# Expert blocks with three up banks, downs three groups behind, and one copy for the results of two groups

### What is the reference?

```python
def ffn(x):                      # B, S, 128; 8 real and 4 zero experts
    logits = einsum('btd,ed->bte', x, gate_w) + expert_bias
    topk_logits, topk_idx = top_k(logits, 2)
    w = softmax(topk_logits) spread over the 12 experts
    h = silu(einsum('btd,efd->btef', x, w1))        # 128 -> 256
    y = einsum('btef,edf->bted', h, w2)             # 256 -> 128
    return einsum('bte,bted->btd', w[..., :8], y) + sum(w[..., 8:]) * x

x = x + 0.5 * ffn(layernorm(x))
x = x + attention(layernorm(x))  # 16 heads of 8, scores + lambda * band prior
x = x + 0.5 * ffn(layernorm(x))
```

### What does the change do?

The up product gets a third PSUM bank (bank 6, which attention uses for its projections), so that up of group n waits for the Silu of group n - 3 instead of n - 2. Down of a group is issued after the up that comes three groups later, instead of two. The results of two neighbouring groups go to the two halves of one bank, and ScalarE copies both with one instruction of 512 columns; the last group of a segment is copied alone where the count is odd. SyncE issues a store two steps later in its loop. In the second expert block, the first sequence's projections move from bank 6 to bank 7, and three waits guard the shared banks.

```diff
-            AHEAD = RX + 3
+            AHEAD = RX + 5
...
-        U, Y, GR, TF = (0, 1), (2, 3), 4, 7
+        U, Y, GR, TF = (0, 1, 6), (2, 3), 4, 7
...
+        BEHIND = 3
+
+        def up_bank(q, g):
+
+            return U[(g + (groups[8] if q == 9 else 0)) % 3]
+
+        def cols_bank(b):
+
+            return M[0] if b else M[1]
...
             def up(q, g, e):
...
-                wait(pe, C["hi_ready"], n - 1)
+                wait(pe, C["hi_ready"], n - 2)
...
-                    o = banks[:, U[n % 2], bass.ts(c, GS)]
+                    o = banks[:, up_bank(q, g), bass.ts(c, GS)]
...
             def down(q, g, e):
                 n = G0[q] + g
                 wait(pe, C["lo_ready"], n + 1)
-                wait(pe, C["y_ready"], n - 1)
+                m = E0[q] + g
+                if g % 2 == 0:
+                    wait(pe, C["y_ready"], n - 2 if g else n - 1)
...
-                        o = banks[:, Y[n % 2], bass.ts(j, P)]
+                        o = banks[:, Y[m // 2 % 2], bass.ts(2 * (m % 2) + j, P)]
...
             def experts(q, nxt=None, b=None, held=None):
-                for g in range(ng + 2):
+                for g in range(ng + BEHIND):
...
-                    if 2 <= g < ng + 2:
-                        down(q, g - 2, held.pop(g - 2))
+                    if g >= BEHIND:
+                        down(q, g - BEHIND, held.pop(g - BEHIND))
...
             def banks_back(q, nxt=None):
 
+                if q == 1:
+                    pe.wait_ge(A["kq_ready"], 1)
...
-                        pe.wait_ge(A["exp_done"], 16 * b + 15 + G0[then] % 2)
+                        pe.wait_ge(A["exp_done"], 16 * b + 15)
                         up(then, 0, held[0])
...
+            pe.wait_ge(A["x_added"], NBATCH)
             experts(8, 9)
...
             def take_y(q, g):
                 n = G0[q] + g
+                m = E0[q] + g
+                if g % 2 == 0 and g + 1 < groups[q]:
+                    return
+                both = g % 2 + 1
                 wait(act, C["down_done"], n + 1)
-                m = E0[q] + g
                 wait(act, y_out[m // 2 % (RY // 2)], 16 * (m // RY))
-                act.activation(y_rows[:, m % RY].rearrange("p j d -> p (j d)"), banks[:, Y[n % 2], 0:GS],
-                               ACT.Copy).then_inc(C["y_ready"], 1)
+                first = m - g % 2
+                act.activation(y_rows[:, first % RY:first % RY + both].rearrange("p a j d -> p (a j d)"),
+                               banks[:, Y[m // 2 % 2], 0:both * GS], ACT.Copy).then_inc(C["y_ready"], both)
...
             def experts(q, nxt=None, zero=()):
-                for g in range(ng + 2):
+                for g in range(ng + BEHIND + 1):
                     if g < ng:
                         silu(q, g)
...
-                    if 2 <= g < ng + 2:
-                        take_y(q, g - 2)
+                    if g > BEHIND:
+                        take_y(q, g - BEHIND - 1)
```

More of the change, by code:

```diff
@@ L594, in turn_tokens_of @@
                 for t in range(KT):
-                    mm = pe.transpose(banks[:, M[0], bass.ts(t, P)], a_xn[:, t, :], ident_f[:])
+                    mm = pe.transpose(banks[:, cols_bank(b), bass.ts(t, P)], a_xn[:, t, :], ident_f[:])
                 mm.then_inc(A["xn_turned"], 1)
@@ L601, in project @@
                 for which, w_hi, w_lo in ((0, wq_hi, wq_lo), (1, wk_hi, wk_lo)):
-                    o = banks[:, M[0], bass.ts(which, L)]
+                    o = banks[:, cols_bank(b), bass.ts(which, L)]
                     pe.matmul(o, w_hi[:], a_xt_hi[:], start=True, stop=False)
@@ L836, in silu @@
                 wait(act, C["lo_ready"], n - 2)
-                u = by_parity(banks[:, U[n % 2], :], True)
+                u = by_parity(banks[:, up_bank(q, g), :], True)
                 act.activation(by_parity(h_f[:, n % 3, :]), u, ACT.Silu)
@@ L883, in token_cols_of @@
                 wait(act, A["v_done"], b)
-                act.activation(a_xt_hi[:], banks[:, M[0], 0:L], ACT.Copy).then_inc(A["xt_hi_ready"], 1)
+                act.activation(a_xt_hi[:], banks[:, cols_bank(b), 0:L], ACT.Copy).then_inc(A["xt_hi_ready"], 1)
             def high_part(b):
@@ L890, in high_part @@
                 for which in range(2):
-                    i = act.activation(kq_hi[:, which, :], banks[:, M[0], bass.ts(which, L)], ACT.Identity,
+                    i = act.activation(kq_hi[:, which, :], banks[:, cols_bank(b), bass.ts(which, L)], ACT.Identity,
                                        bias=bias_col[:, which:which + 1])
@@ L1504, in token_low @@
                 wait(dve, A["xt_hi_ready"], b + 1)
-                dve.tensor_tensor(a_xt_lo[:], banks[:, M[0], 0:L], a_xt_hi[:], ALU.subtract).then_inc(A["xt_ready"], 1)
+                dve.tensor_tensor(a_xt_lo[:], banks[:, cols_bank(b), 0:L], a_xt_hi[:], ALU.subtract).then_inc(A["xt_ready"], 1)
             def low_part_of(b):
@@ L1510, in low_part_of @@
                 for which in range(2):
-                    i = dve.scalar_tensor_tensor(kq_lo[:, which, :], banks[:, M[0], bass.ts(which, L)],
+                    i = dve.scalar_tensor_tensor(kq_lo[:, which, :], banks[:, cols_bank(b), bass.ts(which, L)],
                                                  bias_col[:, which:which + 1], kq_hi[:, which, :], ALU.add, ALU.subtract)
```

### What does the profiler show before the change?

How to read it: one execution, slowest core, us unless ns; L and a number is a source line. 1 busy time by engine, 2 the same in 40 slices (tenths; PEclk the granted TensorE clock), 3 DMA queues, 4 the chain that set the end, 5 groups by cost and what they waited for, 6 DMA issues and landing times.

```text
span 1114.7 us, 37278 instructions
## 1 busy us (share of the span) xinstructions
PE 897.8 (81%) x13558; PEld 607.3 (54%) x13558; DVE 901.9 (81%) x2405; ACT 716.1 (64%) x1486; POOL 635.0 (57%) x699
## 2 busy tenths in 40 slices
PE   2286759889899988998989889999889898886750
PEld 1175624468555576557655765555674454764640
DVE  5778868997899888995699879999979988864824
ACT  2075647577866678668756787666778566685640
POOL 2746775542555565556554655555474554667775
PEclk9999859999999999999999999999999999998975
DMA  8754454255222364228422662122571234636755
GB/s 270 229 117 112 103 166 130 63 101 156 65 66 61 81 136 121 68 64 171 136 68 64 132 147 65 57 62 62 109 189 48 67 90 85 145 110 129 182 124 142
DMA packets 219022, 125.26 MB, mean 112 GB/s; under 512 B 119872, under 2 KB 209069, under 8 KB 218592
## 3 DMA queue, kind: packets, MB, share of 16 engines
q1 hardware_dynamic: 202464, 93.99, 33.3%
q0 software_dynamic: 16384, 28.89, 10.4%
HBM read 36.25 MB, written 65.31 MB: 91 GB/s over the span
## 4 chain that ended last, share of the span: by engine, by line
DVE 36%; PE 34%; issue 14%; ACT 7%; POOL 4%; DMA 4%; SPq 1%; DVEq 0%; POOLq 0%; ACTq 0%
DVE row_max L1478 14%; PE banks L645 6%; DVE h_lo L1339 5%; PE banks L674 4%; PE banks L620 3%; ACT probs L912 2%; PE banks L477 2%; PE banks L612 2%; PE banks L534 2%; PE banks L519 2%; POOL xg L985 2%; PE banks L536 2%; PE banks L686 2%; PE banks L521 2%; PE banks L520 2%
## 5 line engine op out<-in xcount | busy, mean ns | idle before, releaser
L912 ACT ACTIVATE probs<-banks 128x512 f32<-128x512 f32 x512 | 278.3, 597 | 173.7 <-PE banks L645 172.4
L985 POOL DMA_INDIRECT xg<-xs,slots x256 | 262.9, 1027 | 215.8 <-PE banks L645 104.2
L999 POOL DMA_INDIRECT big<-yg,slots x256 | 258.6, 1010 | 162.2 <-PE banks L645 75.0
L1478 DVE TENSOR_REDUCE row_max<-banks 128x2 f32<-128x512 f32 x512 | 328.6, 684 | 22.3 <-PE banks L645 18.4
L1339 DVE TENSOR_TENSOR h_lo<-h_f,h_hi 128x512 bf16<-128x512 f32 x198 | 134.8, 687 | 87.6 <-ACT h_hi L840 84.3
L674 PE MATMUL banks<-probs,v_op 128*32 128x256 f32 x2048 | 179.6, 382 | 5.8 <-ACT ot_sb L905 3.4
L838 ACT ACTIVATE h_f<-banks 128x512 f32<-128x512 f32 x198 | 119.1, 601 | 94.4 <-PE banks L521 93.4
L534 PE MATMUL banks<-w_all,h_hi 128*128 x792 | 149.5, 222 | 32.9 <-DVE h_lo L1339 28.9
L645 PE MATMUL banks<-band_parts,thirds 96*32 96x296 bf16 (+2 forms) x4096 | 173.3, 276 | 0.0
L612 PE MATMUL banks<-k_op,q_in 32*128 32x256 bf16 x1024 | 144.1, 279 | 24.0 <-DVE row_max L1478 17.7
L519 PE MATMUL banks<-x_cols,w_all 128*128 128x256 bf16 x396 | 111.8, 282 | 52.6 <-DMA x_cols<-xg 41.1
(11 more groups left out here) (173 smaller groups left out, 1621.0 us busy)
## 6 DMA issues: line engine op xcount, KB each, us to landing
yg<-y_rows SPq DMA_DIRECT2D x94, 256.0 KB
q_in<-kq_kept SPq DMA_DIRECT2D x96, 64.0 KB
k_op<-kq_kept SPq DMA_DIRECT2D x96, 64.0 KB
xg<-zeros SPq DMA_DIRECT2D x2, 2944.0 KB
xg<-xs,slots POOLq DMA_INDIRECT x256
big<-yg,slots POOLq DMA_INDIRECT x256, 2.8
kq_kept<-kq_hi SPq DMA_DIRECT2D x32, 128.0 KB
kq_kept<-kq_lo SPq DMA_DIRECT2D x32, 128.0 KB
```

The source lines that it names most:

```text
L912: act.activation(probs[:, q % 2, u % 4, :], banks[:, ST[u % 2], :], ACT.Exp).then_inc(A["exp_done"], 1)
L985: pool.indirect_dma_start(xg[q], bass.IndirectOffsetOnAxis(slots[:, q % 4, c, t:t + 1], 0), xs[:, q % 2, t, :], None, bounds_check=CAP[q] ...
L999: pool.indirect_dma_start(y_back[:, i, c, :], None, yg[q], bass.IndirectOffsetOnAxis(slots[:, q % 4, c, t:t + 1], 0)).then_inc(gathered[i] ...
L1478: dve.tensor_reduce(row_max[:, gp, :, qt, j], banks[:, MX[(16 * b + v) % 3], :].rearrange("p (k c) -> p k c", k=2), AX.X, ALU.max).then_in ...
```

### What were the times without the change?

| | before |
|---|---|
| median of 3 runs | 1119.26 us (1119.1 to 1119.53) |
| profiled execution, own time | 1116.65 us |
| its span | 1114.7 us |
| PE busy | 897.8 us (81%) |
| DVE busy | 901.9 us (81%) |
| ACT busy | 716.1 us (64%) |
| POOL busy | 635.0 us (57%) |
| chain that ended last | DVE 36%, PE 34%, issue 14%, ACT 7%, POOL 4%, DMA 4% |

### What was predicted before the run?

Without routing TensorE and ScalarE were both nearly full; with routing no engine was, VectorE and TensorE making each other wait in bursts. Sum: 1119.3 - 12 - 1.5 + 3 = about 1109 us, range 1099 to 1118 us.

### Did it help?

Run time stayed within half a per cent, up by 0.23%.

| | before | after |
|---|---|---|
| median | 1118.71 us (40 runs) | 1120.83 us (40 runs) |
| lowest to highest | 1114.71 to 1122.01 | 1116.63 to 1128.78 |
| profiled execution, own time | 1116.65 us | 1125.76 us |
| its span | 1114.7 us | 1123.6 us |

The ratio of the change to the kernel before is 1.0023, with a 95% interval of 1.0014 to 1.0033: slower by 0.14 to 0.33%. The two profiled executions lie 9 us apart, the medians only 2.1 us, so one trace's total must not be read as the size of the effect. The traces are used here for the place and the kind of a loss, the repeated runs for its size.

What follows compares the result with a forecast made beforehand.

Steps and rivals of the forecast that it cites:

- The gain that was forecast: Expert blocks: a third to a half of down's 28.9 us waiting for h_lo goes, 10 to 14 us.
- ScalarE's term: ScalarE in the expert blocks: joint copies save 22 us of its time, only 1 to 2 us on the path.
- the term for what stands against the gain: Expert blocks: later last copies, one more drain step in each of ten segments and added banks' waits cost 2 to 4 us.
- the way to the slower side that the prediction named: Routed blocks: VectorE limits, slack buys nothing, later results and drain cost 0.4 us a segment or more: 1123 us; slower 0.09.

### Why the prediction of 1109 us was wrong

The forecast was a gain of 10 us, with a range of 1099 to 1118 us; the change came out 0.23% slower (1.0014 to 1.0033), at 1120.83 us against 1118.71.

**The main cause** is a counter that the change makes late for an engine outside of the expert chain. GpSimd paces its scatters and gathers beside an expert block by the count of copied results, y_ready. With downs one group later and results copied in pairs, that count comes two to three steps of ScalarE's loop later. GpSimd waited for it for 83.1 us instead of 54.3 (47.0 + 36.1 against 36.3 + 18.0), norms the first sequences of attention later, and TensorE, whose order is fixed, stood for 11.5 us instead of 0.9 at the transposes of these norms. With GpSimd's pace put on a count that comes as early as before, and nothing else changed, the kernel took 1111.44 us, ratio 0.9953 (0.9936 to 0.9970), 0.70% under the change as made. The same edit in the kernel before gave 0.9990 (0.9978 to 1.0003), so it is no gain of its own.

**A second cause** is the ring of six result slots. At the end of the block without routing the last copy waited 2.33 us for a store, which was issued about 1 us late behind other moves in SyncE's queue and then took 3.9 us. TensorE sat idle for 2.62 us, and soon behind that its granted clock fell from 1.00 to 0.50 (2.4 to 1.2 GHz) for some 7 us. The stretch took 2.0 us more than before, and 2.0 us less with eight slots, where the clock stayed at 1.00. With eight slots and the pace put back the kernel took 1109.59 us, ratio 0.9912 (0.9897 to 0.9927). With eight slots alone it took 1118.3 us, ratio 1.0005 (0.9991 to 1.0019). Eight slots in the kernel before were not run.

**The gain that was forecast exists.** The prediction counted a third to a half of the 28.9 us of waits for h_lo, 10 to 14 us. Those waits fell to 7.1 us, the four routed blocks in the middle gained 0.9 to 1.8 us each (5.4 us together). With the pace alone repaired the whole program gains 0.47%, 5.3 us of 1118.7, and with the slots too 0.88%, 9.8 us, close to the 10 us of the forecast. The term was about right in size if eight slots would give nothing to the kernel before. Not all that leaves the waits for h_lo is gained: TensorE's waits for xn grew from 21.5 to 35.0 us, 13.5 us of the 21.8 that went, presumably since VectorE's bursts stay and TensorE only meets them elsewhere.

**ScalarE's term had the right spacing, but the 1 to 2 us that it was to give are not seen.** From start to start a joint copy takes 0.48 us, as assumed. Undoing the joint copy, with the deeper order kept, made the kernel faster than the change as made: 1114.71 us, ratio 0.9971 (0.9956 to 0.9987). The time saved on ScalarE brought a later signal with it. What the joint copy gives once GpSimd's pace is repaired was not run.

**The step that failed** is the term for what stands against the gain: "the last copy of a pair comes a group later, the drain of each of the ten segments has one more step, ... 2 to 4 us in all". It priced the delay only where the expert chain itself ends. The delay also acts in the middle of every block, on each wait for the count. GpSimd's pace was worth 0.70% (7.8 us), and with the slots the two repairs gave back 1.0023 - 0.9912 = 1.1%, 12.4 us, where 3 us were set down for all costs together. The waits of the kernel before showed the reader of that count: GpSimd waited for y_rows 49 times, 54.3 us. The prediction does not name GpSimd, which was busy for 57% of the span. Over the whole span it has room, but at two places it is on the path: in the second block, where TensorE waits for its norm, and from 985 us to the end, where its moves follow each other every 1.3 us (95 instructions from 985 us on in the kernel before, start to start). The profile's spans of 1.0 us for one move leave out the gap. (The Trainium skill, "Perfetto Trace Analysis", section GPSIMD Engine Instruction, advises to read GpSimd by this spacing; here the two differ by nearly a quarter.) Of the way to the slower side that the prediction named, one half is refuted: slack does buy something, since the routed blocks gain and the repaired kernels are faster. The other half, that the later results cost, was right, but it was priced at 0.4 us a segment and not where the cost lay. The granted clock, which the prediction does not mention, moved too (below).

**What the lateness does not do alone.** Two counts more of delay put on the kernel before gave 1.0025 (1.0005 to 1.0045), 0.25%, where 0.70% came back by the repair in the changed kernel. The loss needs both the late count and the deeper order. How these two share it inside the second block was not taken apart.

**Still open: the granted clock.** Over the eight traces the time of the first stretch and of the block without routing goes with the mean clock that TensorE was granted there; in the second stretch it does so less (0.77 with +3.4 us, but 0.76 with -0.8). Each field has the clock (1.00 is the 2.4 GHz level, and a mean below it means part of the stretch at 1.2 GHz) and the difference in time to the kernel before, in us. The first stretch is the first expert block up to the second's first h_lo, the second runs from there to attention's first maximum:

| kernel | first stretch | second stretch | block without routing |
|---|---|---|---|
| before | 0.98 | 0.78 | 1.00 |
| before, GpSimd's count from h_hi | 0.93, +1.5 | 0.78, 0.0 | 1.00, 0.0 |
| before, GpSimd's count two later | 0.92, +3.3 | 0.78, +1.0 | 1.00, +0.3 |
| after, eight slots | 0.92, +1.6 | 0.77, +3.4 | 1.00, -2.0 |
| after, pace put back | 0.89, +3.3 | 0.78, +0.9 | 0.92, +2.6 |
| after, both | 0.85, +4.3 | 0.76, -0.8 | 1.00, -2.2 |
| after | 0.85, +4.6 | 0.73, +5.7 | 0.92, +2.0 |
| after, one copy a group | 0.82, +8.2 | 0.79, -1.4 | 0.93, +3.5 |

In the block without routing the idle time comes first and the fall behind it. In the first stretch neither the pace nor the slots bring the clock back, and some 3 us of its differences are scatter between executions, since kernels with the old order show them too; the rest may belong to the deeper order. Over repeated executions the mean clock of the change was 0.949 (42 runs) against 0.958 of the kernel before (29 runs), and 0.953 and 0.955 with the pace and with both repairs (6 runs each). So a part of what the change lost, and of what the repairs gave back, comes through the clock. How much, no run separates. Nor was the change run without its three waits that guard the shared banks; whatever they cost, the kernel with both repairs gains 0.88% with them.

Within the first block, from 60 to 80 us (length; PE, PEld, DVE, ACT, POOL busy with instructions; clock, DMA share, GB/s):

before:

```profile
60.00:80.00 20.00, 16.40 (x183) 14.06 (x181) 18.92 (x51) 15.16 (x35) 10.02 (x10) 1.00 0.54 110
```

after:

```profile
60.00:80.00 20.00, 15.29 (x157) 13.76 (x156) 18.89 (x52) 12.95 (x27) 9.82 (x10) 0.83 0.48 89
```

TensorE runs 157 matmuls instead of 183 there. No run separates whether the clock falls first or the work.

### What carries over to other kernels?

Before a chain is made deeper or its outputs are joined, list every reader of each counter that moves, also those that only pace themselves by it; a reader that paces itself by the end of the chain should be put on a count near its beginning. An engine with 57% of busy time can still be the one that the fixed order of a full engine stands behind. When a short wait costs more than its length, as 2.33 us cost 4 us here, compare the granted clock behind it in both traces. And a ring that just suffices for single items has to be sized again when the items come later or in pairs.

### What did the hardware show that was not expected?

The granted clock differed between orders of the same matmuls in the first block, 1.00 in all three traces of the old order against 0.72 to 0.91 in the five of the deeper one, from 60 to 80 us, with the same instructions on TensorE over the whole program. An idle time of 2.62 us on a TensorE that had been busy was followed by some 7 us at the lower clock. And the store of a pair of results, with GpSimd's indirect moves beside it (DMA share 0.88 in the window), held its slots for about 549.95 - 546.00 = 3.9 us from its issue, three groups' time, so that a ring of three pairs left no reserve at the end of a block.
